# A four-layer transformer stack on one core: scores ahead of the turned product, one gate block a head later, and the set-up loads in another order

## What was changed

TensorE does `scores` of batch i ahead of `turned` of batch i-1 in every head slot of both attention phases. In phase C gate block 7 of batch i-3 goes from head slot 7 to 8 on TensorE, ScalarE and VectorE; the turned maxima of the first half go from slot 9 to 10; the down projection's first half waits for four gated blocks instead of eight. In the set-up the four bias columns of K and Q are a small load of their own, the layer-norm rows are loaded for 16 partitions instead of 128 (into the buffers `exT` and `ey`), only what is needed early is loaded ahead of batch 0's stacks, and the rest of W0, the modulation weights and x tiles 2 and 3 are loaded behind them. TensorE projects batch 1, and ScalarE and VectorE cut batch 0's parts, ahead of the work on the constants. The modulation matmuls go from the set-up to slot 12 of batch 0. The head rows of the K stacks are written by ScalarE in slots 0 to 3 of batch 0 instead of by GpSimd. The diff, cut to its core:

```diff
@@ -50,12 +50,12 @@
 PACK128 = [("ident", 128), ("tri", 128), ("sign", 128), ("dmask", 64), ("desc", 8), ("base", 8),
-           ("ql", 16), ("qr", 4), ("sgate", 1), ("bqk", 4), ("bc1", 2), ("bc2", 1), ("be1", 2),
-           ("wg", 16), ("bv", 256), ("bvc", 2), ("bout", 2), ("rms", 2), ("heads", 8), ("wgb", 8), ("ggb", 8), ("be2", 256),
-           ("lng", 256), ("lnb", 256), ("mod_b", 8), ("b1", 32), ("b2", 32)]
+           ("ql", 16), ("qr", 4), ("sgate", 1), ("bc1", 2), ("bc2", 1), ("be1", 2),
+           ("wg", 16), ("bv", 256), ("bvc", 2), ("bout", 2), ("rms", 2), ("heads", 8), ("wgb", 8), ("ggb", 8), ("mod_b", 8), ("b1", 32), ("b2", 32)]
 PACK64 = [("cond", 16), ("wc1c", 256), ("we1", 256), ("ggw", 8), ("mod_w", 1024)]
 PACKW0 = [("wqk", 512), ("wv", 256), ("wc1", 256), ("wc2", 128)]
-PACKPRE = [("wout", 256), ("we2", 256), ("pe", 256), ("wvn", 256)]
+PACKPRE = [("we2", 256), ("wout", 256), ("pe", 256), ("wvn", 256)]
+PACK16 = [("be2", 256), ("lng", 256), ("lnb", 256)]
 PACKW3 = [("wqk", 512), ("wv", 256)]
...
@@ -405,13 +415,16 @@
             w0r = w0.rearrange("(k p) n -> p k n", p=P)
+            prer = pre.rearrange("(k p) n -> p k n", p=P)
+            mod_at = at64["mod_w"][0]
             sp.dma_start(W0[:, :, 0:2 * E], w0r[:, :, 0:2 * E]).then_inc(wqk_in, 16)
+            sp.dma_start(cqk[:, :], bqk).then_inc(bqk_in, 16)
             sp.dma_start(c128[:, :], pack128).then_inc(consts_in, 16)
-            sp.dma_start(c64[:, :], pack64).then_inc(consts_in, 16)
-            sp.dma_start(prew[:, :, 0:npre], pre.rearrange("(k p) n -> p k n", p=P)).then_inc(pre_in, 16)
-            sp.dma_start(W0[:, :, 2 * E:n0], w0r[:, :, 2 * E:n0]).then_inc(w0_in, 16)
-            for n in range(1, 4):
-                x_load(Run(None, n))
+            sp.dma_start(c64[:, 0:mod_at], pack64[:, 0:mod_at]).then_inc(consts_in, 16)
+            x_load(Run(None, 1))
+            sp.dma_start(prew[:, :, 0:E], prer[:, :, 0:E]).then_inc(pre_in, 16)
+            sp.dma_start(exT[0:B, :, :].rearrange("p a e -> p (a e)"), pack16[:, 0:2 * E]).then_inc(ln_in, 16)
+            sp.dma_start(ey[0:B, 0, :], pack16[:, 2 * E:3 * E]).then_inc(ln_in, 16)
 
...
@@ -453,9 +466,15 @@
                 parts_store(A, Run(None, 0), w)
-            for hf in range(2):
-                for w in (1, 0):
-                    stack(A, Run(None, 0), hf, w)
+            for w in (1, 0):
+                stack(A, Run(None, 0), 0, w)
+            sp.dma_start(prew[:, :, E:npre], prer[:, :, E:npre]).then_inc(pre_in, 16)
+            for w in (1, 0):
+                stack(A, Run(None, 0), 1, w)
+            sp.dma_start(W0[:, :, 2 * E:n0], w0r[:, :, 2 * E:n0]).then_inc(w0_in, 16)
+            sp.dma_start(c64[:, mod_at:n64], pack64[:, mod_at:n64]).then_inc(mod_in, 16)
+            for n in (2, 3):
+                x_load(Run(None, n))
             for w in (1, 0):
...
@@ -583,15 +602,6 @@
 
-            def head_rows(n):
-
-                wide = [MROWS, 8, S]
-                nc.gpsimd.tensor_tensor(Kst[n // 2][QROWS:SROWS, n % 2 * 8:n % 2 * 8 + 8, :],
-                                        c128[QROWS:SROWS, at128["heads"][0]:at128["heads"][1]].unsqueeze(2).to_broadcast(wide),
-                                        zrow[QROWS:SROWS, 0, :].unsqueeze(1).to_broadcast(wide), ALU.add)\
-                    .then_inc(consts_set, 1)
-                pool.wait_ge(consts_set, CONSTS - 4 + n + 1)
-
             def inverse_rms(src, dst, squared, r, done, used, guarded, guard_added):
...
@@ -770,6 +775,11 @@
             project(A, xt[:, 0], w0at, 0, LO_BANK)
+            pe.wait_ge(xt_in[1], 16)
+            pe.wait_ge(A.high_cut, 1)
+            project(A, xt[:, 1], w0at, 1, HI_BANK)
+            pe.wait_ge(A.high_cut, 2)
+            project(A, xt[:, 1], w0at, 0, LO_BANK)
             pe.wait_ge(consts_in, 32)
...
@@ -780,21 +790,10 @@
             last.then_inc(pre_pe, 1)
-            pe.wait_ge(xt_in[1], 16)
-            pe.wait_ge(A.high_cut, 1)
-            project(A, xt[:, 1], w0at, 1, HI_BANK)
-            pe.wait_ge(A.high_cut, 2)
-            project(A, xt[:, 1], w0at, 0, LO_BANK)
             pe.wait_ge(pre_in, 16)
             pe.wait_ge(pre_act, 1)
             for k in range(KB):
                 last = mm(ps[0:B, 1, 0:E], fph[:, k, :], preat("we2", k, 0, E), start=k == 0, stop=k == KB - 1)
-            last.then_inc(pre_pe, 1)
-            for n in range(4):
-                for k in range(KB):
-                    lo = n * E + k * P
-                    last = mm(ps[:, 2, 16 * (2 * n + k):16 * (2 * n + k) + 16], c6("mod_w", lo, lo + P), cond,
-                              start=True, stop=True)
             last.then_inc(pre_pe, 1)
...
@@ -819,6 +818,7 @@
                 if h == 5:
+                    pe.wait_ge(pre_in, 32)
                     pe.wait_ge(pre_dve.sem, PRE_GATED)
...
@@ -842,8 +842,16 @@
                     last.then_inc(pre_pe, 1)
+                if h == 12:
+                    pe.wait_ge(mod_in, 16)
+                    pe.wait_ge(pre_dve.sem, PRE_FIELD)
+                    for n in range(4):
+                        for k in range(KB):
+                            lo = n * E + k * P
+                            last = mm(ps[:, 2, 16 * (2 * n + k):16 * (2 * n + k) + 16], c6("mod_w", lo, lo + P), cond,
+                                      start=True, stop=True)
+                    last.then_inc(pre_pe, 1)
                 if h == 14:
-                    pe.wait_ge(pre_dve.sem, PRE_FIELD)
                     for t in range(TH):
...
@@ -1018,12 +1026,12 @@
                     pe.wait_ge(pre_dve.sem, PRE_SET)
-                    pe.wait_ge(consts_set, CONSTS)
+                    pe.wait_ge(heads_set, 4)
                 for h in range(H):
+                    if i.has(0):
+                        scores(A, i, h)
                     if i.has(-1):
                         turned(A, i.at(-1), h)
-                    if i.has(0):
-                        scores(A, i, h)
                     if i.is_(0) and h == 9:
...
@@ -1125,8 +1133,8 @@
                         maxima(C, i.at(-1), 1, HI_BANK)
-                    if h in (2, 4, 6, 7) and i.has(-3):
-                        m = {2: 4, 4: 5, 6: 6, 7: 7}[h]
+                    if h in (2, 4, 6, 8) and i.has(-3):
+                        m = h // 2 + 3
                         pe.wait_ge(act_done, (i.n - 3) * HB + m - int(alone(i)))
...
@@ -1166,9 +1174,11 @@
                         if h == 9:
-                            pe.wait_ge(act_done, (i.n - 2) * HB)
+                            pe.wait_ge(act_done, (i.n - 2) * HB - 4)
                             if i.has(-2):
                                 pe.wait_ge(C.pv_read, i.n * 2 - 2)
+                        if h == 10:
+                            pe.wait_ge(act_done, (i.n - 2) * HB)
                         t, first_m = (h - 9) // 2, (h - 9) % 2 * 4
...
@@ -1203,10 +1213,10 @@
                 for h in range(H):
+                    if i.has(0):
+                        scores(C, i, h)
                     if i.has(-1):
                         turned(C, i.at(-1), h)
-                    if i.has(0):
-                        scores(C, i, h)
                     between(h)
...
@@ -1233,18 +1243,19 @@
             def bias0(k):
-                return c("bqk", k, k + 1)
-
-            act.wait_ge(consts_in, 32)
+                return cqk[:, k:k + 1]
+
+            act.wait_ge(bqk_in, 16)
             for w in (1, 0):
                 high(A, Run(None, 0), w, bias0)
+            for w in (1, 0):
+                high(A, Run(None, 1), w, bias0)
+            act.wait_ge(consts_in, 32)
             act.wait_ge(pre_pe, 1)
             for k in range(KB):
                 last = go(fph[:, k, :], ps[:, 0, 32 + 16 * k:48 + 16 * k], ACT.Relu, bias=c("be1", k, k + 1))
             last.then_inc(pre_act, 1)
-            for w in (1, 0):
-                high(A, Run(None, 1), w, bias0)
-            act.wait_ge(pre_pe, 4)
+            act.wait_ge(pre_pe, 3)
             go(rotT[:, :, :].rearrange("p m e -> p (m e)"), bank(3), ACT.Copy).then_inc(pre_act, 1)
...
@@ -1272,8 +1283,13 @@
                         probabilities(A, i.at(-1), h)
+                    if i.is_(0) and h < 4:
+
+                        go(Kst[h // 2][QROWS:SROWS, h % 2 * 8:h % 2 * 8 + 8, :],
+                           c128[QROWS:SROWS, at128["heads"][0]:at128["heads"][1]].unsqueeze(2)
+                           .to_broadcast([MROWS, 8, S]), ACT.Copy).then_inc(heads_set, 1)
                     if i.is_(0) and h == 4:
-                        act.wait_ge(pre_pe, 6)
+                        act.wait_ge(pre_pe, 5)
                         go(fpT[:, :, :].rearrange("p k b -> p (k b)"), ps[:, 3, 0:32], ACT.Copy).then_inc(pre_act, 1)
...
@@ -1412,8 +1428,21 @@
 
+            def low_parts(a, r, w):
+
+                whole, high, mid, low = rest[:, w], parts[:, w, 0], parts[:, w, 1], parts[:, w, 2]
+                at = r.n * 2 + 2 - w
```

(82 more changed lines are left out.)

## The program it belongs to

```python
x = x + L0(x, cond)   # 16-head attention with biases, a coherence gate, a field term, output projection
x = x + L1(x, cond)   # a fixed quaternion rotation of each token (folded into matrices in the set-up)
x = x + L2(x, cond)   # RMS norm, gate, top 2 of 8 experts, three-layer MLP per expert
x = x + L3(x, cond)   # norm, 16-head attention, norm, then _swiglu:

def _attention(x, Wq, Wk, Wv, Wo):
    attn = jnp.einsum('blhd,bmhd->bhlm', q, k) / scale
    p = jax.nn.softmax(attn, axis=-1)
    o = jnp.einsum('bhlm,bmhd->blhd', p, v).reshape(B, L, D)
    return o @ Wo.T

def _swiglu(x, gate_w, hid_w, out_w):
    return jax.nn.silu(x @ gate_w.T) * (x @ hid_w.T) @ out_w.T
```

## Where the time went without the edit

| | |
|---|---|
| median of 3 runs | 1853.58 us (1851.56 to 1854.56) |
| profiled execution | 1849.3 us, span 1847.8 us |
| TensorE busy | 1636.4 us (89%), mean granted clock 0.963 |
| VectorE, ScalarE, GpSimd busy | 838.4, 781.0, 521.8 us |
| TensorE busy, 0 to 110 us of the span | 74.30 us, granted clock 0.86 |
| TensorE busy, 110 to 700 us | 519.21 us, granted clock 0.97 |
| TensorE busy, 1300 to 1848 us | 507.11 us, granted clock 0.99 |

### One profiled run, no edit

How to read it: one execution, slowest core, us unless ns; L and a number is a source line. 1 busy time by engine, 2 the same in 40 slices (tenths; PEclk the granted TensorE clock), 3 DMA queues, 4 the chain that set the end, 5 groups by cost and what they waited for, 6 DMA issues and landing times.

```text
span 1847.8 us, 30997 instructions
## 1 busy us (share of the span) xinstructions
PE 1636.4 (89%) x9842; PEld 1265.3 (68%) x9843; DVE 838.4 (45%) x1934; ACT 781.0 (42%) x1581; POOL 521.8 (28%) x833
## 2 busy tenths in 40 slices
PE   5789989988759999999999846899989999999997
PEld 3456656656448888888888723677767777777766
DVE  6768868778730000000000034555555555555533
ACT  1466666666512222222222224554444454544431
POOL 2335544555430000000000044334324334332000
PEclk7999999999969999999999967999999999999999
DMA  5555545545522112122122144233322322332100
GB/s 166 176 139 141 138 113 141 134 126 145 182 99 88 54 68 82 34 88 69 53 82 85 34 114 117 76 78 79 86 71 78 86 78 78 86 85 68 36 10 13
DMA packets 130760, 169.94 MB, mean 92 GB/s; under 512 B 15041, under 2 KB 106961, under 8 KB 129873
## 3 DMA queue, kind: packets, MB, share of 16 engines
q1 hardware_dynamic: 108352, 118.41, 23.9%
q0 software_dynamic: 12496, 40.64, 6.6%
q10 hardware_dynamic: 9792, 9.44, 1.4%
HBM read 108.65 MB, written 55.59 MB: 89 GB/s over the span
## 4 chain that ended last, share of the span: by engine, by line
PE 70%; DVE 9%; issue 7%; DMA 6%; ACT 4%; SPq 2%; POOL 1%; ACTq 0%; DVEq 0%; POOLq 0%
PE ps L1069 14%; PE ps L1094 11%; PE ps L1078 7%; PE ps L1060 6%; PE ps L1174 6%; PE ps L763 6%; PE ps L882 5%; PE ps L868 4%; PE ps L858 3%; DMA Qst<-qk_parts 2%; PE ps L897 2%; PE ps L917 2%; PE ps L1158 2%; DVE mx L1549 1%; DMA qk_parts<-parts 1%
## 5 line engine op out<-in xcount | busy, mean ns | idle before, releaser
L1549 DVE TENSOR_REDUCE mx<-ps 128x2 f32<-128x512 f32 x512 | 349.0, 689 | 187.0 <-PE ps L858 163.2
L1256 ACT ACTIVATE pr<-ps 128x512 f32<-128x512 f32 x512 | 296.3, 599 | 98.9 <-PE ps L868 87.0
L1094 PE MATMUL ps<-xnT,ew 128*128 128x256 f32 x1024 | 250.0, 389 | 34.8 <-DVE hid L1755 20.6
L1069 PE MATMUL ps<-hid,ew 128*128 128x256 f32 x1152 | 255.3, 380 | 1.4 <-ACT hid L1331 1.2
L1736 DVE TENSOR_TENSOR ey<-ps,eb 128x512 f32<-128x512 f32 x36 | 24.9, 692 | 498.9 <-PE ps L1078 498.9
L858 PE MATMUL ps<-Kst,Qst 96*128 96x256 bf16 x1024 | 201.5, 280 | 46.1 <-DMA Qst<-qk_parts 24.7
L1094 PEld LDWEIGHTS ps<-xnT,ew 128*128 128x128 f32 x1024 | 186.7, 192 | 77.0 <-DVE hid L1755 30.1
L1069 PEld LDWEIGHTS ps<-hid,ew 128*128 128x128 f32 x1152 | 216.4, 190 | 30.5 <-ACT hid L1331 3.0
L868 PE MATMUL ps<-Qst,Kst 120*128 120x256 bf16 x1024 | 199.3, 276 | 29.1 <-ACT pr L1256 27.2
L868 PEld LDWEIGHTS ps<-Qst,Kst 120*128 120x128 bf16 x1024 | 88.1, 99 | 112.9 <-ACT pr L1256 41.2
L858 PEld LDWEIGHTS ps<-Kst,Qst 96*128 96x128 bf16 x1024 | 97.2, 99 | 74.3 <-DVE mx L1549 27.2
(11 more groups left out here) (235 smaller groups left out, 2211.2 us busy)
## 6 DMA issues: line engine op xcount, KB each, us to landing
qk_parts<-parts SPq DMA_DIRECT2D x64, 384.0 KB, 2.7
Kst<-qk_parts SPq DMA_DIRECT2D x64, 192.0 KB
Qst<-qk_parts SPq DMA_DIRECT2D x64, 192.0 KB
ex<-expert_in SPq DMA_DIRECT2D x37, 256.0 KB, 2.7
expert_out<-ey ACTq DMA_DIRECT2D x36, 256.0 KB, 2.1
Kst<-qk_parts SPq DMA_DIRECT2D x64, 128.0 KB
Qst<-qk_parts SPq DMA_DIRECT2D x64, 128.0 KB
ew<-in_W POOLq DMA_DIRECT2D x16, 512.0 KB, 5.9
```

The costliest lines, as they stand in the source:

```text
L1069: last = mm(bank(2 + m, 0), w2[:, k, m * P:m * P + P], hid[:, 0, k, :], start=k == 0, stop=k == MB - 1)
L1094: last = mm(bank(b, u), Wgu[:, k, lo:lo + P], n2T[:, k, :], start=k == 0, stop=k == KB - 1)
L1256: go(pr[:, h % 8, :, :].rearrange("p a s -> p (a s)"), bank(T_BANK + h % 2), ACT.Exp, scale=SCALE).then_inc(a.exp_done, 1)
L1549: v.reduce_max(mx[:, :, h], two(S_BANK + h % 2), axis=AX).then_inc(a.s_max, 1)
```

## On the chip

Faster: a run takes 1.2% less time than it did.

The changed kernel takes 1827.95 us (median of 4 runs, 1827.03 to 1837.57) beside 1852.57 us of the kernel before in the same comparison: a ratio of 0.9875, 95% interval 0.9843 to 0.9907, so 23 us faster, between 17 and 29.

What follows compares the result with a forecast made beforehand. The prediction took TensorE, in program order, to bound steady batches and a chain of constants, parts, HBM round trip and stacks to bound the head; 4 + 2 + 12 = 18 us gained gave 1836 us, between 1823 and 1849.

Steps and rivals of the forecast that it cites:

- The sum of 18 us: Whole kernel: gains of 4 us at the head, 2 us from the order and 12 us from gate block 7, so 1836 us.
- Gate block: Phase C: block 7 moved from head 7 to 8 removes 0.9 us idle in each of 13 full batches, 12 us gained.
- Order of scores and turned: Attention phases: scores ahead of turned gains 7 us at waits for exponentials, loses 5 us at VectorE's maxima; 2 us counted.
- The strongest way to the other side: Both attention phases: ScalarE fed later, 0.5 us slip in each of 32 batches, 16 us against 12, 1858 us; slower 0.07.
- Head: Set-up: first parts ready about 5 us earlier without waiting for the constants; not all kept, 4 us gained.
- a reason why not all would be kept: Head: W0's rest, c64's last weights and two x tiles go in front of batch 1's store; 4 of 5 us counted.
- batch 1's second stack: End of the head: the 18.28 us before this stack still sits behind four unchanged 1 MB loads, limiting the head's gain.

## Review

### Why the forecast time was right, and which of its terms were not

**The main cause.** The forecast was 1836 us, between 1823 and 1849; measured were 1828. The kernel became 23 us faster (ratio 0.9875, interval 0.9843 to 0.9907) mainly because TensorE no longer stands in front of gate block 7 in phase C. With only phase C's slots moved (block 7 from head 7 to head 8, with what follows it) the kernel took 0.9904 of the time before, 18 us less (13 to 23), and a full batch of phase C fell from 43.58 to 42.37 us. The order of scores and turned gave 5 us alone, and the set-up's part 1.7 us, which is not clear of noise. That one head more and the projection between block 6 and block 7 would take the idle time away was the reasoning of the prediction, and it held. The sum of 18 us is nearer to the 23 than its terms deserve: two of them were too small, and the third, the head, was too large.

**Gate block, forecast 12 us, measured 18 (13 to 23): right mechanism, mis-sized term.** The prediction took 0.9 us from the gap before block 7 and 13 batches. A full batch lost 1.20 us. TensorE before, at block 7 (start us, us, and in brackets the idle time before it):

```profile
1517.36 0.38 PE L858 MATMUL ps<-Kst,Qst 96*128 96x256 bf16 x2
1518.68 1.99 PE L1094 MATMUL ps<-xnT,ew 128*128 128x256 f32 x8 [0.94 <-DVE hid L1755]
```

The row gives 0.94 us idle because the modelled end of the matmul before it lies 0.16 us behind the point where the next could have started (two matmuls of attention take 0.22 us in the chain and 0.38 in the timeline), and the block itself ran 0.10 us longer after the wait (1.83 us to the next block's start, at 1520.51, against 1.73). 0.94 + 0.16 + 0.10 = 1.20. Fewer batches have the full 1.20 us than the 13 counted: in the changed kernel's trace nine intervals of phase C have it. From the values of batch 2 of phase C to the end that trace is 17.0 us shorter: 10.8 in these nine, 3.9 in the four other intervals and 2.3 behind the last batch's values, where a wait of 1.4 us in front of the down projection is gone. The trace with the slots alone has 13.6 us between batches 2 and 15. So the size of one stall and the count of batches were both off, in opposite directions.

**Order of scores and turned, forecast 2 us, measured 5 (2.6 to 8.2): right side, wrong way of counting.** The prediction took 0.22 us from each of 33 waits for exponentials and added 0.22 us to each of 21 waits for maxima. With the order alone, between 258 and 447 us the first kind fell from 9.0 us in 14 waits to 4.9 in 7, because the second wait of a batch vanished outright, and the second kind fell from 5.1 to 3.4 us. Only part came back, 3.7 us in front of two other groups of matmuls, for ScalarE's copies of the maxima. It all lies in phase A, whose full batches fell from 27.48 to 27.06 us; in phase C they stayed at 43.58. The strongest way to the other side, ScalarE fed later in both phases and 1858 us, did not come: no full batch became longer.

**Head, forecast 4 us, not found: this step failed.** The prediction said that the first parts would be ready 5 us earlier, because they no longer wait for the constants to land, and that most of this would be kept. With the set-up's part alone the ratio was 0.9991 (0.9977 to 1.0005), which is 1.7 us with none inside the interval and 4 just inside, and the profiled execution was 3.1 us longer. Two things were missed, in opposite directions:

- The parts were ready 8.7 us earlier (16.5 against 25.2 us), not 5, and mostly for another reason. VectorE's first subtraction began 2.0 us earlier (12.27 against 14.23 us), and that is all that the constants can have to do with it. The other 6.7 us came from two of VectorE's subtractions. They had taken 4.03 and 4.08 us instead of 0.69 while GpSimd wrote the head rows (15.56 to 23.17 us), and the change took those rows from GpSimd. Both facts stood in the timeline before. With only the head rows moved, the first scores began at 30.47 us instead of 38.16, the same head start, and the kernel took 0.9980 of the time (0.9968 to 0.9992).
- The head start was gone one batch later: batch 0's values began 7.5 us earlier than before, batch 1's 1.9 us later. The 1.4 MB of loads put off behind batch 0's stacks (the rest of W0, the modulation weights and two x tiles) have the largest part in this. SyncE's store of batch 1 was issued at 32.09 us, though its parts were ready at 27, because issuing the two x tiles ahead of it alone took 5.32 us. Meanwhile the time in which the DMA engines have little to do had only moved. Each line below, of the busy times by stretch, is eight microseconds of that kind, first before and then after; its columns are the busy time of TensorE, its weight loads, VectorE, ScalarE and GpSimd, the granted clock, the DMA engines' busy share (0.16 in both) and GB/s:

```profile
18.00:26.00 8.00, 8.00 (x32) 5.93 (x30) 7.83 (x8) 1.57 (x4) 5.09 (x2) 0.68 0.16 49
```

```profile
8.00:16.00 8.00, 7.06 (x28) 5.44 (x26) 3.59 (x6) 4.31 (x9) 0.00 (x0) 1.00 0.16 46
```

With the four loads issued early again, in that idle time, and the set-up alone, batch 1's values began at 73.97 us instead of 79.81, and the kernel took 0.9973 of the time before (0.9962 to 0.9984). The prediction had named these loads as a reason why not all would be kept; it priced them at 1 us of 5, and they cost 5.8 us at batch 1.

The loss between these two batches can be split. From batch 0's values to batch 1's, the kernel before and the one with only the head rows moved both took 23.74 us, at a granted clock of 1.00. The changed kernel took 33.14 us at 0.79: TensorE waited 4.3 us for stacks instead of 0.2, and it was busy for 25.4 us instead of 18.7. Of these 6.7 us more, 1.9 are the modulation matmuls, which the change had put into this stretch. The rest goes with the lower clock; eight matmuls of 128x256 took 3.78 us instead of 1.99. With the loads early and the set-up alone it took 26.98 us at 0.94, and the waits for stacks were 0.2 us again. So the modulation matmuls were a further cost that the prediction left out: before, they ran at 24.6 us, ahead of batch 0's scores, where TensorE had to wait anyway.

The prediction also said that batch 1's second stack stays behind four 1 MB loads. It does, and after the change TensorE waits 2.91 us for that stack. But before, behind the same four loads, TensorE waited only 0.2 us, and 0.5 us in the changed kernel with the put-off loads early, so the 2.91 us belong to the put-off loads.

Not settled: what lowered the clock at the head, and why the early loads gain nothing in the full change. From 0 to 110 us the granted clock was 0.86 before, 0.81 after and 0.91 with the loads early. In the changed kernel with the loads early, 7.6 us were in hand at batch 1, 4.0 at the end of phase A and none at batch 2 of phase C, and nothing can be told in the time (0.9852 against 0.9875, overlapping intervals). Its profiled execution had a lower granted clock from 1050 to 1200 us (0.76 against 0.81), which is one execution and no proof.

### What to carry to other kernels

Price a stall inside a software pipeline by the distance between starts of the same work in two batches, not by the idle figure in front of one instruction (the idle was 0.94 us and the batch lost 1.20), and count the batches that really have it (nine or ten here, not 13). Ahead of anything else compare each instruction's time at the head with its usual time, since one that takes six times as long can point to a second engine in its way, and moving that engine's work may be the whole gain. Loads that are put off don't vanish: count what they will then stand in front of in the same queue, and whether the queue was idle where they stood. The same holds for matmuls that are moved out of a stretch in which TensorE had to wait anyway.

### What the runs showed of the hardware that was not expected

VectorE's subtraction of two SBUF tiles of 128x512 takes 0.69 us alone and took 4.03 us when it started 0.12 us after a GpSimd operation on 24 partitions; the next took 4.08 us beside the second GpSimd operation, and the pair of those took 7.61 us. Beside the later pair of head rows (from 51.49 us, 7.28 us for both) a VectorE operation on 16x256 that takes 0.34 us alone started 1.2 us into the first and took 2.51 us. In both places VectorE's operation ended 0.1 to 0.5 us after the GpSimd operation that it had met (taking half of the pair's time for each), so it looks held until the other's end, and not slowed in proportion. The Trainium skill, page "SBUF — State Buffer", section "Who interferes with whom", says that a VectorE instruction with two SBUF inputs contends with a GpSimd instruction that reads SBUF, and that of two that contend for the shared ports the one that comes later fully blocks. The traces agree for the subtractions: 4.03 us before, 0.69 us once the same rows were written by ScalarE.

ScalarE writes the four pieces of head rows in 7.3 us; GpSimd needed 7.61 us for two of them.
